# Mixture-of-experts loop of a cross-attention kernel: one tile at a time with the rows stationary, or units of two or three tiles with the weights stationary

## The chip, the cores and the metric

The kernel runs on one core of one Trainium2 chip. The metric is the device time of one execution in microseconds (us), lower is better. The core has five engines with instruction streams of their own: TensorE (PE; its weight loads are listed as PEld), VectorE (DVE), ScalarE (ACT), GpSimd (POOL) and SyncE (SP, which here only starts transfers). They meet in semaphores: an instruction ends with an increment, another engine waits until a count is reached.

## The reference

`x` is 4 batches of 512 rows of width 512, `ctx` has 512 rows for each batch. Everything is float32.

```
h = layernorm(x)
x = x + softmax(h @ ctx.T / sqrt(512), masked) @ ctx        # per batch
z = layernorm(x).reshape(2048, 512)
logits = z @ router.T                                       # 8 experts
gates  = softmax of the two largest logits of each row
for e in 8 experts:                                         # w_in[e]: 2048 x 512, w_out[e]: 512 x 1024
    a, b = split(z @ w_in[e].T)
    acc += gate[:, e] * ((silu(a) * b) @ w_out[e].T)
out = x + acc + bias
```

Each of the 2048 rows goes to two experts, so the experts have 4096 places to compute, 32 tiles of 128 rows if they divided evenly. The runs are rounded up to whole tiles for each expert, which gives 36 tiles with this input.

## The kernel before

All products of width 512 are made in three passes on split operands: a value is kept as HI, its copy in the matmul's own reduced float32 format ("fp32r" in the rows), and LO, the rest; `PASSES` is HI*HI, HI*LO, LO*HI. ScalarE makes the HI parts, VectorE and GpSimd the LO parts.

**Attention**, 16 tiles of 128 rows, one batch of context at a time (`slot`, `scores`, `read`). After each batch comes a second layernorm: `root` (ScalarE, a square root) and `root_out` (VectorE, five small steps) give `rstd`. The normalised rows are stored to `xn_rows` in DRAM (`store_rows`, by SP), and the residual with the bias goes to the output (`base_out`, by GpSimd).

**Routing**, a serial chain on VectorE (`step` waits after each instruction) with a few matmuls: the two largest logits, the position of each row within its expert, then one-hot tables (`lane_hot`, `tile_hot`) whose product (32 matmuls, L606) lists for every tile which row (`token_of`), which output row (`target_of`) and which gate (`gate_of`) each of its 128 lanes has. `plan` holds for each tile its expert, whether weights change, and whether it is live.

**Expert loop**, a hardware loop over up to 39 tiles, of which 36 are live. The hidden width of an expert is cut into `CHUNKS` = 4. Of a tile t:

- GpSimd gathers 128 rows by index from DRAM (`gather`, L412), two tiles ahead.
- PE turns them (`x_turn`, four 128x128 transposes, L484); ScalarE (`x_hi`, L821) and VectorE (`x_lo`, L1170) split them into `rowsT[0]`.
- `up(t, c)`, L626: 12 matmuls. The stationary operand is a 128x128 piece of the turned rows, the moving one 512 columns of `win`. The result has rows in partitions.
- ScalarE's `silu` (L826), VectorE's `product` (L1176); `g_turn(t, c)`, two more transposes on PE (L484); `g_hi` (L831, ScalarE) and `g_lo` (L1180, VectorE) split the result out of PSUM.
- `down(t, c)`, L644: 6 matmuls of 512 columns. After the fourth, VectorE multiplies by the gate (`y_out`, L1188) and GpSimd adds the 128 rows into the output in DRAM by index (L458).

When the expert changes, the new weights (6 MB, loaded by SP meanwhile) are split chunk by chunk as the last tile of the old expert leaves them: `win_split` and `wout_split` on ScalarE (L756), `win_lo` on VectorE (L1162), `wout_lo` on GpSimd (L396). In all other tiles each of these places holds a tiny copy (`sink_...`) that keeps the semaphore counts. The program order on PE is written out in `tile(t)`: other matmuls stand between each product and the matmul that uses it.

## Time and profile before

| | |
|---|---|
| median of 3 runs | 862.01 us (860.87 to 864.21) |
| span of the profiled execution | 860.2 us (1.8 below the median) |
| PE busy | 802.8 us, 93% |
| PE weight loads (PEld) busy | 659.5 us, 77% |
| VectorE / ScalarE / GpSimd busy | 396.0 / 318.6 / 323.7 us |
| mean granted TensorE clock | 0.968 of full speed |

The span runs from the first to the last instruction; no other time of the profiled execution is recorded, so sums are made against the span and 1.8 us are added to compare with the median. A busy time is the union of the instructions' durations, so PE at 93% means that some matmul was in flight, not that the array ran at its peak. A number in brackets behind a row is idle time of that engine just before it, with what ended it. Three stretches follow each other: attention (0 to about 160 us), routing (to 201.6 us, the first `up`) and the expert loop (to about 847 us), then the last transfer.

### The profile page before, as it was taken

The page shows a single profiled execution, that of the slowest core. Times are in us where ns is not written, and L with a number is a line of the kernel's source. Part 1 is how long each engine was busy: PE and PEld are TensorE (multiplying, and loading weights), DVE is VectorE, ACT ScalarE, POOL GpSimd, SP SyncE. Part 2 cuts the span into 40 slices and gives each one's busy share as a digit, 9 for nine tenths or more (in the row PEclk, how much of TensorE's full clock was granted, in tenths as well). Part 3 has the DMA queues.
Part 4 walks back from the last instruction along what each step waited for, and adds up shares of the span by engine and source line. Part 5 has one row for each costly group of instructions (what it writes and reads, how often), then busy time and mean ns, then how long its engine had stood idle before and what let it go on. Part 6 is the DMA issues. An engine that isn't in the chain of part 4 may idle for free.

```text
span 860.2 us, 17726 instructions
## 1 busy us (share of the span) xinstructions
PE 802.8 (93%) x3892; PEld 659.5 (77%) x3893; DVE 396.0 (46%) x826; ACT 318.6 (37%) x780; POOL 323.7 (38%) x371
## 2 busy tenths in 40 slices
PE   5899999349999999999999999999999999999993
PEld 5778788248888888888888888888888888888882
DVE  4786774995222723263452272222362227226321
ACT  3555647203222622262352262222352226226321
POOL 4335253724112551246272254112173126414621
PEclk9999999759999999999999999999999999999997
DMA  8523453403611281119145128111136122811211
GB/s 279 182 90 131 156 214 123 171 0 106 250 24 24 72 286 32 24 24 329 24 178 176 26 85 279 24 24 28 33 134 219 24 32 92 267 24 24 36 25 24
DMA packets 28512, 92.48 MB, mean 108 GB/s; under 512 B 3344, under 2 KB 3344, under 8 KB 24400
## 3 DMA queue, kind: packets, MB, share of 16 engines
q1 hardware_dynamic: 19104, 68.44, 21.6%
q0 software_dynamic: 9392, 23.86, 13.1%
q8 instruction: 6, 0.10, 0.0%
q14 instruction: 10, 0.08, 0.0%
HBM read 262.95 MB, written 18.09 MB: 327 GB/s over the span
## 4 chain that ended last, share of the span: by engine, by line
PE 85%; DVE 6%; issue 2%; POOL 1%; ACT 0%; DVEq 0%; ACTq 0%; POOLq 0%
PE bank L626 46%; PE bank L644 23%; PE bank L484 7%; PE bank L526 4%; PE bank L509 3%; PE bank L541 1%; DVE work L1070 1%; POOL wout L422 1%; DVE bn L890 0%; DVE resid L964 0%; PE bank L606 0%; DVE bn L968 0%; DVE probs L1152 0%; DVE rows L925 0%; DVE wout L1113 0%
## 5 line engine op out<-in xcount | busy, mean ns | idle before, releaser
L626 PE MATMUL bank<-win,rowsT 128*128 128x512 f32 x1740 | 430.4, 397 | 0.9 <-DVE rowsT L1170 0.9
L626 PEld LDWEIGHTS bank<-win,rowsT 128*128 128x128 f32 x1740 | 318.5, 188 | 64.2 <-DVE rowsT L1170 1.1
L644 PE MATMUL bank<-wout,gT 128*128 128x512 f32 x864 | 222.4, 399 | 0.0
L1176 DVE TENSOR_TENSOR work<-bank,work 128x256 f32<-128x256 f32 x145 | 61.3, 423 | 282.4 <-ACT work L826 277.3
L644 PEld LDWEIGHTS bank<-wout,gT 128*128 128x128 f32 x864 | 154.1, 188 | 33.1 <-DVE gT L1180 6.0
L826 ACT ACTIVATE work<-bank 128x256 f32<-128x256 f32 x145 | 56.0, 386 | 321.1 <-PE bank L626 321.1
L407 POOL COPY sink_pool<-ones 128x1 f32<-128x1 f32 x119 | 21.9, 188 | 284.7 <-ACT sink_act L811 280.8
L396 POOL TENSOR_TENSOR wout<-raw_out,wout 128x1024 fp32r<-128x1024 f32 x30 | 94.0, 3150 | 33.3 <-ACT wout L756 28.4
L1180 DVE TENSOR_TENSOR gT<-bank,gT 128x256 fp32r<-128x256 f32 x144 | 60.0, 417 | 60.4 <-ACT gT L831 60.4
L1162 DVE TENSOR_TENSOR win<-raw_in,win 128x2048 fp32r<-128x2048 f32 x28 | 72.7, 2596 | 22.7 <-ACT win L756 22.7
L831 ACT ACTIVATE gT<-bank 128x256 fp32r<-128x256 f32 x144 | 54.9, 381 | 71.5 <-PE bank L484 71.5
L458 POOL DMA_INDIRECT out<-probs,idx_to x36 | 57.4, 1595 | 55.1 <-DVE probs L1188 48.8
L352 POOL TENSOR_TENSOR win<-raw_in,win 128x512 f32 (+1 forms) x30 | 39.3, 1336 | 62.6 <-ACT win L685 62.5
L756 ACT ACTIVATE win<-raw_in 128x2048 fp32r<-128x2048 f32 x32 | 61.3, 1916 | 3.0 <-issue 3.0
L484 PE MATMUL bank<-ident,work 128*128 128x128 f32 x288 | 54.7, 271 | 0.0
L484 PEld LDWEIGHTS bank<-ident,work 128*128 128x128 f32 x288 | 40.0, 139 | 18.8
L412 POOL DMA_INDIRECT rows<-xn_rows,idx x38 | 38.3, 1009 | 33.1 <-POOL idx L447 30.8
L526 PE MATMUL bank<-win,wout 128*128 128x512 f32 (+1 forms) x192 | 49.7, 409 | 0.1
L811 ACT COPY sink_act<-ones 128x1 f32<-128x1 f32 x239 | 38.8, 190 | 26.3 <-issue 23.6
L509 PE MATMUL bank<-win,rowsT 128*128 128x512 f32 (+1 forms) x192 | 47.6, 397 | 0.0
L484 PE MATMUL bank<-ident,rows 128*128 128x128 f32 x220 | 33.9, 277 | 9.7 <-DVE rows L925 4.6
L509 PEld LDWEIGHTS bank<-win,rowsT 128*128 128x128 f32 x192 | 36.9, 192 | 7.8
(149 smaller groups left out, 632.2 us busy)
## 6 DMA issues: line engine op xcount, KB each, us to landing
raw_in<-w_in SPq DMA_DIRECT2D x152, 1024.0 KB
raw_out<-w_out SPq DMA_DIRECT2D x152, 512.0 KB
raw_in<-ctx_cols SPq DMA_DIRECT2D x4, 1024.0 KB, 5.4
raw_in<-ctx_rows SPq DMA_DIRECT2D x4, 1024.0 KB, 6.3
out<-resid POOLq DMA_DIRECT2D x4, 1024.0 KB, 5.1
xn_rows<-raw_out SPq DMA_DIRECT2D x14, 256.0 KB, 2.1
resid<-x SPq DMA_DIRECT2D x1, 2048.0 KB, 11.5
resid<-x SPq DMA_DIRECT2D x2, 512.0 KB, 3.8
```

The source lines that it names most:

```text
L396: return pool.tensor_tensor(wout[:, LO, c, :], raw_out[:, c, :], wout[:, HI, c, :], ALU.subtract)
L458: pool.indirect_dma_start(out, bass.IndirectOffsetOnAxis(idx_to[:], 0), probs[:, 0, :], None, compute_op=ALU.add).then_inc(y_added, 16)
L484: mm = pe.transpose(dst[:, k * P:(k + 1) * P], src[:, k * P:(k + 1) * P], ident[:])
L509: mm = pe.matmul(b_scores[j % 2][:], rowsT[j % 2][:, s, k, :], ctx_part(par, 0, v, k), start=False, stop=(m == 3 * KD))
L526: mm = pe.matmul(b_read[:], probsT[j % 2][:, s, k, :], ctx_part(par, 1, v, k), start=(m == 0), stop=(m == 3 * KM - 1))
L626: mm = pe.matmul(b_h[c][:], rowsT[0][:, s, k, :], win[:, v, c, k * CF:(k + 1) * CF], start=(m == 0), stop=(m == 3 * KD - 1))
L644: mm = pe.matmul(b_y[:], gT[c % 2][:, s, k, :], wout[:, v, c, k * D:(k + 1) * D], start=(c == 0 and m == 0), stop=(c == CHUNKS - 1 and m = ...
L756: return act.activation(dst[:, HI, c, :], raw[:, c, :], ACT.Copy)
L826: act.activation(silus[c % 2], b_h[c][:, 0:CG], ACT.Silu).then_inc(silu_done, 1)
L1162: dve.tensor_tensor(win[:, LO, c, :], raw_in[:, c, :], win[:, HI, c, :], ALU.subtract).then_inc(win_ready[c], 1)
L1176: dve.tensor_tensor(gated[c % 2], b_h[c][:, CG:CF], silus[c % 2], ALU.mult).then_inc(g_done, 1)
L1180: dve.tensor_tensor(gT[c % 2][:, LO, :, :].rearrange("p k q -> p (k q)"), b_gT[c % 2][:, 0:CG], gT[c % 2][:, HI, :, :].rearrange("p k q -> ...
```

## The change

- A pass of the expert loop is now a **unit** of two tiles, or three where the expert's last tiles are an odd number (`unit(u, n, e)`); an expert has at least two tiles. Each of the 8 experts owns 16 fixed places of 128 rows (`PLACES` = 128, `expert_at`), and `plan` is one word per unit. The loop has `UNITS` = 24 passes at most.
- `up(u, p, n, e)`: the hidden width is cut into 8 pieces p of 128. The weights are the stationary operand, the unit's turned rows the moving one, n*128 = 256 or 384 columns. The result has hidden features in partitions, so `g_turn` is gone. `silu`, `product`, `g_hi`, `g_lo` work on 384 columns in both kinds of unit; `g_lo` now reads two operands in SBUF.
- `down(u, p, n, e)` keeps its shape, 3 matmuls of 512 columns per tile and piece.
- Three tiles are gathered, turned and split per unit, in units of two as well. `y_out` writes three tiles, and GpSimd adds three blocks of rows, each add waiting until the one before has landed (`add_y`).
- The gates are no longer part of the one-hot product. They are written as 8 more columns behind each row of `xn_rows` (`dense`, 32 bytes for each of 2048 rows, one transfer by SP) and come with the gathered rows (`gates_in`). The first gather waits for that transfer. The one-hot table `tile_hot` is made by 32 instructions of 128x128.
- Routing's tables lie in `resid`, so VectorE waits for the last residual to have reached DRAM before it starts. The LO parts of `win` chunks 2 and 3, which GpSimd made at that point, are made by VectorE after `x_lo(0)`.
- The weight splits happen only where the expert changes, in halves, with no small copies in other units. Weight transfers are unconditional, one expert after the other.
- The square root of both layernorms is an Ln and an Exp on ScalarE and three steps instead of five on VectorE.

The core of the diff:

```
-            def up(t, c):
-                if c == 0:
-                    pe.wait_ge(xT_ready, t + 2)
-                pe.wait_ge(win_ready[c], t + 2)
-                pe.wait_ge(g_done, 4 * t + c + 1)
-                m = 0
-                for k in range(KD):
-                    for s, v in PASSES:
-                        mm = pe.matmul(b_h[c][:], rowsT[0][:, s, k, :], win[:, v, c, k * CF:(k + 1) * CF],
-                                       start=(m == 0), stop=(m == 3 * KD - 1))
-                        m += 1
-                mm.then_inc(h_ready, 1)
+            def up(u, p, n, e):
+                c, s = divmod(p, KS)
+                pe.wait_ge(xT_ready, NP * u + NP)
+                pe.wait_ge(win_ready[c], 2 * e + 2)
+                pe.sem_inc(order, 1)
+                pe.wait_ge(g_done, FB * u + p + 1)
+                for half in range(2):
+                    m = 0
+                    for k in range(KD):
+                        at_f = k * CF + half * CG + s * P
+                        for v, w in PASSES:
+                            mm = pe.matmul(b_h[p % 2][half][:, 0:n * P], win[:, w, c, at_f:at_f + P], xT[:, v, k, 0:n * P],
+                                           start=(m == 0), stop=(m == 3 * KD - 1))
+                            m += 1
+                    mm.then_inc(h_ready, 1)
...
+            def unit(u, n, e):
+                for p in range(FB):
+                    up(u, p, n, e)
+                    if p:
+                        down(u, p - 1, n, e)
+                x_turn(u + 1)
+                down(u, FB - 1, n, e)
...
+            def add_y(u, place, triple):
+                pool.wait_ge(y_added, 16 * NP * u + 16)
...
+                for j in range(NP):
+                    if j:
+                        pool.wait_ge(y_added, 16 * (NP * u + j) + 16)
+                        pool.sem_inc(order, 1)
+                    pool.wait_ge(y_copied, NP * u + NP + j + 1)
+                    pool.sem_inc(order, 1)
+                    pool.indirect_dma_start(out, bass.IndirectOffsetOnAxis(idx_to[:, j:j + 1], 0), y_rows[:, j, :], None,
+                                            compute_op=ALU.add).then_inc(y_added, 16)
...
+            pool.wait_ge(dense_stored, 16)
+            pool.wait_ge(tokens_ready, 2)
+            gather(0, 0)
+            for c in range(CHUNKS):
+                for k in range(KS):
+                    wout_lo(c, k, 0)
...
+            sp.wait_ge(dense_ready, 1)
+            sp.dma_start(xn_tiles[:, :, D:DX], dense).then_inc(dense_stored, 16)
...
+                act.activation(ve[:, 1, cols], ve[:, 0, cols], ACT.Ln).then_inc(rs_log, 1)
+                act.wait_ge(rs_log, r + 1)
+                act.activation(ve[:, 2, cols], ve[:, 1, cols], ACT.Exp, scale=-0.5).then_inc(rs_guess, 1)
...
+            def g_lo(u, p):
+                dve.wait_ge(gT_hi, FB * u + p + 1)
+                dve.tensor_tensor(gT[p % 2][:, LO, :], gated[p % 2], gT[p % 2][:, HI, :], ALU.subtract).then_inc(gT_ready, 1)
...
+            dve.wait_ge(out_based, 32)
+            for i in range(2):
+                dve.wait_ge(rest_based[i], 16)
```

On PE, one pass of the loop before, from `up(t, 1)` to `down(t, 3)` (rows that only handle registers are left out). `bank` is PSUM, `rowsT` the turned rows, `gT` the turned products.

```order
L626 MATMUL bank<-win,rowsT 128x512 x12
...
L484 MATMUL bank<-ident,work 128x128 x2
...
L626 MATMUL bank<-win,rowsT 128x512 x12
...
L484 MATMUL bank<-ident,work 128x128 x2
...
L644 MATMUL bank<-wout,gT 128x512 x6
...
L484 MATMUL bank<-ident,rows 128x128 x4
```

The same engine in the loop after, the start of a unit of three and, behind the dots, its end with the next unit's transposes. Here `turned` holds both the turned rows and the products, and the gathered rows lie in `resid`.

```order
L658 MATMUL bank0<-turned,win 128x384 x12
L658 MATMUL bank1<-turned,win 128x384 x12
...
L672 MATMUL bank4<-wout,turned 128x512 x3
L672 MATMUL bank5<-wout,turned 128x512 x3
L672 MATMUL bank6<-wout,turned 128x512 x3
...
L510 MATMUL bank7<-ident,resid 128x128 x4
...
L510 MATMUL bank0<-ident,resid 128x128 x4
L510 MATMUL bank1<-ident,resid 128x128 x4
```

The transposes between `up` and `down` are gone; the four of a tile's rows became twelve per unit, standing ahead of the unit's last `down`.

On VectorE, at the end of a unit in which the expert changes: product and `g_lo` of the last piece, a half of `win_lo`, the three `x_lo`, the last two halves and the three `y_out`.

```order
L1183 TENSOR_TENSOR resid<-bank3,resid 128x384
L1187 TENSOR_TENSOR turned<-resid,turned 128x384
L1164 TENSOR_TENSOR win<-raw_in,win 128x1024
...
L1170 TENSOR_TENSOR turned<-bank7,turned 128x4x128
...
L1170 TENSOR_TENSOR turned<-bank0,turned 128x4x128
...
L1170 TENSOR_TENSOR turned<-bank1,turned 128x4x128
L1164 TENSOR_TENSOR win<-raw_in,win 128x1024 x2
...
L1194 TENSOR_SCALAR resid<-bank4,gate_of 128x512
```

The next unit's first `up` waits for the third `x_lo`, which now stands behind a half of `win_lo` where the expert changes; before, one `x_lo` per tile stood in the middle of the pass.

## Rows read from the trace of the kernel before

**Rows 1.** Windows: busy us of each engine, then granted clock, DMA share, GB/s.

```profile
160.00:198.00 38.00, 13.33 (x62) 12.96 (x62) 35.40 (x54) 4.21 (x6) 19.05 (x9) 0.51 0.26 90
202.00:847.00 645.00, 645.00 (x3036) 524.88 (x3034) 245.82 (x507) 222.22 (x617) 231.55 (x290) 1.00 0.33 97
847.00:860.30 13.30, 0.00 (x0) 0.00 (x0) 0.81 (x2) 0.00 (x0) 1.78 (x3) 0.58 0.17 20
```

**Rows 2.** The page's costliest group: count, busy us, mean ns, idle before.

```profile
L626 PE MATMUL bank<-win,rowsT 128*128 128x512 f32 x1740 | 430.4, 397 | 0.9 <-DVE rowsT L1170 0.9
```

**Rows 3.** Timeline, VectorE's first instruction at the first and the last expert change.

```profile
281.94 2.29 DVE L1162 TENSOR_TENSOR win<-raw_in,win 128x2048 fp32r<-128x2048 f32 x1 [1.86 <-ACT win L756]
...
781.57 2.29 DVE L1162 TENSOR_TENSOR win<-raw_in,win 128x2048 fp32r<-128x2048 f32 x1 [1.87 <-ACT win L756]
```

**Rows 4.** Timeline of PE, start us, us: the same place of two tiles.

```profile
400.84 2.89 PE L626 MATMUL bank<-win,rowsT 128*128 128x512 f32 x12
...
418.67 2.89 PE L626 MATMUL bank<-win,rowsT 128*128 128x512 f32 x12
```

**Rows 5.** Timeline, PE's weight loads: logits (full clock), one-hot product (half clock).

```profile
156.34 1.86 PEld L541 LDWEIGHTS bank<-router,raw_out 128*128 128x128 f32 x16 [0.21 <-ACT raw_out L727]
...
184.05 3.49 PEld L606 LDWEIGHTS bank<-wout 128*128 128x128 f32 x16 [9.44 <-issue]
```

**Rows 6.** The page's group of `product`; the instructions of `x_hi` and `x_lo`.

```profile
L1176 DVE TENSOR_TENSOR work<-bank,work 128x256 f32<-128x256 f32 x145 | 61.3, 423 | 282.4 <-ACT work L826 277.3
L821 ACT ACTIVATE rowsT<-bank x37: 591/606/607, 200.2 to 840.3; 128x512 fp32r<-128x512 f32 x37
...
L1170 DVE TENSOR_TENSOR rowsT<-bank,rowsT x37: 690/693/693, 200.9 to 841.0; 128x512 fp32r<-128x512 f32 x37
```

**Rows 7.** Timeline, GpSimd and VectorE at an expert change.

```profile
293.07 7.99 POOL L396 TENSOR_TENSOR wout<-raw_out,wout 128x1024 fp32r<-128x1024 f32 x2 [4.07 <-ACT wout L756]
...
295.27 3.52 DVE L1162 TENSOR_TENSOR win<-raw_in,win 128x2048 fp32r<-128x2048 f32 x1
```

**Rows 8.** Timeline of routing.

```profile
159.62 0.28 DVE L1069 TENSOR_REDUCE rows<-bank 128x16 f32<-128x128 f32 x1
...
162.46 8.91 DVE L1070 TENSOR_TENSOR work<-work,rows 128x128 f32<-128x128 f32 x1
...
178.11 2.29 DVE L1113 TENSOR_TENSOR wout<-places,lane_ids 128x2048 fp32r<-128x2048 f32 x1
...
193.52 0.20 DVE L1141 TENSOR_SCALAR token_of<-bank 128x42 int32<-128x42 f32 x1 [0.79 <-PE bank L606]
...
195.02 1.07 POOL L412 DMA_INDIRECT rows<-xn_rows,idx  x1 [0.94 <-POOL idx L429]
...
201.60 5.74 PE L626 MATMUL bank<-win,rowsT 128*128 128x512 f32 x24 [0.89 <-DVE rowsT L1170]
```

**Rows 9.** The four stores of the residual (L368, `out<-resid`).

```profile
DMA to landing us min/median/max: 4.8/5.1/10.6
```

**Rows 10.** The page's DMA issues: KB each, us to landing.

```profile
rows<-xn_rows,idx POOLq DMA_INDIRECT x38, 3.4
out<-probs,idx_to POOLq DMA_INDIRECT x36, 4.9
...
router<-router_cols SPq DMA_DIRECT2D x1, 16.0 KB, 13.6
```

**Rows 11.** Timeline of one second layernorm in attention.

```profile
92.19 1.28 ACT L681 ACT_TABLE_LOAD   x1
...
96.73 0.65 PE L484 MATMUL bank<-ident,rows 128*128 128x128 f32 x4 [1.05 <-DVE rows L925]
```

**Rows 12.** Timeline, the last add.

```profile
848.94 1.59 POOL L458 DMA_INDIRECT out<-probs,idx_to  x1 [1.74 <-DVE probs L1188]
```

**Rows 13.** GpSimd's sequencer, passes without a tile, its last wait: duration ns, starts us.

```profile
L462 POOLq TENSOR_LOAD <-plan x3: 286/290/749, 849.1 to 851.5; - x3
...
L57 POOLq DRAIN  x1: 6324/6324/6324, 853.7 to 853.7; - x1
```

697 lines of the change are left out of this document (338 added, 359 removed).

## The prediction

> **What bounds the kernel now.** I read the windows by stage first, then the costliest groups, then the timeline of one tile. In the loop (202 to 847 us) PE is busy for the whole stretch at full clock, while VectorE, ScalarE and GpSimd are busy for 246, 222 and 232 of 645 us [rows 1]; the 1740 matmuls of `up` waited 0.9 us in all [rows 2]. So three quarters of the span is worth what PE's instruction stream costs. Routing (160 to 198 us) is different: PE 13 of 38 us at half clock, VectorE 35 [rows 1], a chain on VectorE and then on transfers. The last 13.3 us hold next to no work [rows 1]: the last add, and waiting.
>
> What one matmul costs is not its mean of 397 ns [rows 2], since they overlap. It is the distance between starts: 12 matmuls of 512 columns take 2.89 us, the last of them about 0.39, so (2.89 - 0.39)/11 = 0.227 us [rows 4]. 512 columns at 2.4 GHz are 0.213; 0.0137 us come on top of each. A tile repeats after 418.67 - 400.84 = 17.83 us [rows 4]. 72 matmuls are 16.34, so the 12 transposes and the changes between kinds cost 1.49, 0.124 each. The weight load in front of a matmul is hidden under the one before. Its floor shows where the moving side is 8 columns wide: (1.86 - 0.19)/15 = 0.111 us, and at half clock (3.49 - 0.33)/15 = 0.211 [rows 5].
>
> **Units.** Of seven expert changes the first is at 281.94 us, the last at 781.57 [rows 3]; by their distances (89.2, 53.5, 71.3, 124.9, 89.2, 71.4) over 17.83 and by the loop's two ends the experts have 5, 5, 3, 4, 7, 5, 4, 3 tiles, 36 in all. That makes 15 units: 9 of two tiles and 6 of three.
>
> **The loop, PE.** `up` has 192 matmuls per unit, of 256 or 384 columns, where two tiles had 96 and three had 144 of 512. The streamed columns are the same; what changes is how often the extra is paid, and that a load of 0.111 must hide under 0.107 us of streaming. No row has a 256-column matmul. Bounds: 0.111 (the load alone) and 0.135 (the load, 0.111, plus 0.0137 and some of the streaming uncovered). I take streaming plus the same extra: 0.107 + 0.0137 = 0.120 and 0.160 + 0.0137 = 0.174, nearest to the 512-column row, as these are the same instructions with fewer columns.
> - Unit of two: 192 x 0.120 = 23.1, `down` 48 x 0.227 = 10.9, 12 transposes 1.5: 35.5 us, against 35.7 for two tiles before. The 16 transposes of `g_turn` saved (2.0) are eaten by 96 more extras (1.3) and the third tile's 4 transposes (0.5).
> - Unit of three: 192 x 0.174 = 33.4, 72 x 0.227 = 16.3, 1.5: 51.2, against 53.5.
>
> **The loop, waits.** At a unit's end `up(u+1, 0)` needs the third `x_lo`. Counted from the end of `up(u, 7)`: `down(6)` 1.4 us, transposes to 2.9, three `x_hi` of 0.6 [rows 6] to about 3.9, one more `x_lo` of 0.69 [rows 6] to 4.7, while PE's last `down` ends at 4.0. 0.7 us stay open in a unit of two, and 1.2 in the two of them where half a `win_lo` stands ahead; in units of three both `down`s are longer and nothing is open. Nine units: 7 us, 0.7 each. Inside a unit the chain product, `g_hi`, `g_lo` has 384 columns: by 0.42 us for 256 in `product` [rows 6] about 0.55 each, ready 2.1 us after `up(p)` ends and needed after 4.3. Covered. ScalarE and VectorE stay under 3 us of work in each 4.3.
>
> Sum of the loop: 9 x 36.2 + 6 x 51.2 = 633 us. Before it was 847.0 - 201.6 = 645.4, with one idle `up` of a 37th tile. **-12 us** (bounds: at 0.111 for both kinds of extra about -30; at 0.135 +14).
>
> **A rule against it.** At an expert change VectorE's `win_lo`, two operands in SBUF, took 3.52 us instead of 2.29, and GpSimd's two `wout_lo` 7.99 [rows 7], while `x_lo`, with one operand in PSUM, never took over 0.693 in 37 times [rows 6]. `g_lo` had a PSUM operand and now has two in SBUF, so it can be held. I count how often that matters: `wout_lo` runs in 7 units, 5 of them of three tiles, where the slack is over 4 us; in the other two, 3 pairs of halves could overrun a slack of 2 us by about 0.5. Under 3 us, none in the sum. The Trainium skill, "SBUF — State Buffer", says that VectorE with two SBUF inputs and GpSimd take an exclusive lock on one port pair for the whole instruction; by that rule alone, with all 56 halves of `wout_lo` of about 1.2 us in front of a `g_lo` and nothing covering it, the sum would be 67 us worse. The trace agrees on the lock.
>
> **Attention.** Each batch's `root` loads a function table, 1.28 us, and later PE waits 1.05 for the normalised rows [rows 11]. One table now serves Ln and Exp, and two small steps of 0.2 go. PE's waits at that place are four like this one. **-4** (0 to -6).
>
> **Routing.** Term by term:
> - Start. VectorE began at 159.62 [rows 8]. Now it waits for the last residual, issued at 161.5, to land: 4.8 to 10.6 us [rows 9]. The store that is issued beside 2 MB of weights is this one, so near 10: start at 171, +11.5.
> - One step of VectorE took 8.91 us [rows 8] where its like takes 0.3, beside GpSimd's two splits of `win`; that work moves: -8.6.
> - Six small steps fewer: -0.9. One-hots and their matmuls took 193.5 - 178.1 = 15.4 [rows 8]; now 2 x 2.29, 32 of about 0.2 and 1.3 for the last matmuls, 12.3: -3.1.
> - The gates' store follows the one-hots: 2048 pieces of 32 bytes. Bounds: 3.4 us (a gather of 256 KB) and 13.6 (router, 512 such pieces, behind other loads) [rows 10]. I take 10, nearer the router, the only transfer made of such pieces. Then, as before, 1.1 us to the gather's issue [rows 8]; three gathers at 1.05, the last 3.4 to land [rows 10]; transposes, `x_hi`, `x_lo` and the clock-keeping matmuls 3.3. From the one-hot result to `up`: 19.9 instead of 201.6 - 193.4 = 8.2, +11.7. The plan, some 28 steps of 0.2, lies beside this.
>
> Together **+11** (0 with a gates' store of 3.4 us and an early residual; +20 with one of 17).
>
> **The end.** Before: the add starts 1.9 us after the last matmul, lands 4.9 later [rows 10, 12]. Now three adds, each issued 0.7 after the one before landed: the third at 1.9 + 2 x 5.6 = 13.1. GpSimd then walks through the passes without a unit, 24 - 15 = 9 instead of 3, at (851.5 - 849.1)/2 = 1.2 us [rows 13], and ends with a DRAIN of 6.3 us [rows 13]. Issue to DRAIN was 4.8; with six more passes 12.0. If the DRAIN has a length of its own: 13.1 + 12.0 + 6.5 = 31.6 instead of 13.2, +18. If it ends 6.2 after the last landing, +12. The only transfers that it could wait for had landed by 853.8, right after it began at 853.7, so I hold it for GpSimd's own length and take **+18**.
>
> **Sum.** 860.2 - 4 + 11 - 12 + 18 = 873 as span, 875 as median (+1.8).
>
> **Rivals.**
> 1. Narrow matmuls come cheaper, so it ends faster. Place: the 1728 matmuls of 256 columns. If the extra of 0.0137 is a share of the columns, or hidden when the array has little to stream, they run at 0.111 to 0.114, and 384 columns at 0.160 to 0.170: -16 to -31 more, 844 to 859. For it: at half clock weight loads stood exactly 0.211 apart, with no extra [rows 5]. Against: nothing full-speed shows it. It decides below about 0.111 us per 256 columns with the other terms as summed, or with a shorter end. The skill's page "TensorE: Matmul & The Clock Gate", section on the back-to-back gap, has N/2.4 + 2.5 ns; at 109 and 162.5 ns that gives -32. At 512 columns it says 216 where the trace has 227.
> 2. The short ends are short: gates stored in 3.4 us, DRAIN ended by the landing: -7 and -6, 862. For it: 64 KB is little. No measurable change.
> 3. The load isn't covered: 0.135 or more per 256 columns, +26 us, 901; with the load's whole 188 ns exposed it would be about 990. Against: loads do stand 0.111 apart.
> 4. The gates' store takes 17 us or more, or the boundary waits double: 882 to 890.
>
> **Chances.** Sum as worked out 45%; rival 1 22%; rival 2 15%; rival 3 5%; rival 4 13%. Slower than 866.3 (over 0.5%, about what this measurement can tell from no change) 58%; within it 18%; faster 24%. Range 850 to 893: rival 1's lower half and rival 3 stay outside. The sum's own range is 865 to 885.
>
> **What would show it.** Starts of 256-column matmuls 0.120 apart, of 384 0.174; units of 36.2 and 51.2 us; first `up` near 208; VectorE's routing from 171 with no long instruction; a third add 13 us after the last matmul. The prediction is wrong above all if 256-column matmuls are not at 0.120: each 0.01 us is 17 us.

## The result, and the profile after

| | before | after |
|---|---|---|
| median of the timed runs, us | 863.11 (860.87 to 865.07) | 899.02 (898.76 to 901.09) |
| ratio after / before, 95% interval | | 1.043 (1.041 to 1.046) |
| span of the profiled execution, us | 860.2 | 897.2 |
| first `up` / last matmul ends, us | 201.6 / 847.0 | 215.2 / 866.1 |

The changed kernel is 4.3% slower. The prediction had 875 us, range 850 to 893: slower was right, the size was not, and the time lies outside the range. Of the 24 us between the forecast span (873) and the measured one (897.2), 17.5 are in the loop, 3.8 in routing and 2.9 in attention.

Windows of the changed kernel (routing, loop, end; columns as in [rows 1]). In this and all later blocks rows between those shown are left out:

```profile
core 0: us, PE busy (x) PEld busy (x) DVE busy (x) ACT busy (x) POOL busy (x), PEclk, DMA share, GB/s
160.00:215.00 55.00, 21.06 (x88) 18.97 (x88) 35.26 (x99) 5.90 (x8) 14.87 (x14) 0.53 0.39 131
215.00:866.20 651.20, 633.77 (x3924) 589.62 (x3924) 271.50 (x400) 239.81 (x356) 210.18 (x187) 1.00 0.36 98
866.20:897.20 31.00, 0.00 (x0) 0.00 (x0) 2.07 (x3) 0.00 (x0) 4.74 (x3) 0.57 0.20 26
```

In the loop PE is busy for 633.8 of 651.2 us; in the kernel before it never waited [rows 1, 2]. The page's groups show where it waits now, and a group that was not there:

```profile
L658 PE MATMUL bank<-turned,win 128*128 128x256 f32 (+1 forms) x2880 | 427.7, 305 | 13.8 <-DVE turned L1170 8.5
L672 PE MATMUL bank<-wout,turned 128*128 128x512 f32 x864 | 220.9, 395 | 7.7 <-DVE turned L1187 7.7
L836 ACT ACT_TABLE_LOAD x15 | 19.2, 1283 | 41.2 <-PE bank L658 41.2
```

`up` (L658) waits 13.8 us, 9.4 of it at unit boundaries; `down` (L672) waits 7.7. The mean of 305 ns mixes two shapes, so the distance between starts is read from PE's timeline, one eighth of a unit of two (`up` and `down` of one piece) and one of a unit of three:

```profile
492.78 3.04 PE L658 MATMUL bank<-turned,win 128*128 128x256 f32 x24
495.65 1.55 PE L672 MATMUL bank<-wout,turned 128*128 128x512 f32 x6
...
379.11 4.35 PE L658 MATMUL bank<-turned,win 128*128 128x384 f32 x24
383.30 2.24 PE L672 MATMUL bank<-wout,turned 128*128 128x512 f32 x9
```

With the last of each taken off, as under [rows 4], (3.04 - 0.28)/23 = 0.120 us for 256 columns and (4.35 - 0.34)/23 = 0.174 for 384. Without waits a unit of two is 35.5 us and one of three 51.5. The price of the matmuls was right to 0.3 us a unit (51.2 was forecast for three tiles).

**A unit boundary.** Rows of the timeline, from `down(6)` of a unit of two to the next `up`:

```profile
480.42 1.55 PE L672 MATMUL bank<-wout,turned 128*128 128x512 f32 x6
481.33 0.52 ACT L841 ACTIVATE turned<-resid 128x384 fp32r<-128x384 f32 x1 [1.65 <-DVE resid L1183]
481.82 1.47 PE L510 MATMUL bank<-ident,resid 128*128 128x128 f32 x12
482.45 1.58 ACT L831 ACTIVATE turned<-bank 128x512 fp32r<-128x512 f32 x3 [0.60 <-PE bank L510]
483.04 1.64 PE L672 MATMUL bank<-wout,turned 128*128 128x512 f32 x6
483.08 1.89 DVE L1170 TENSOR_TENSOR turned<-bank,turned 128x512 fp32r<-128x512 f32 x3 [0.64 <-ACT turned L831]
485.54 2.17 PE L658 MATMUL bank<-turned,win 128*128 128x256 f32 x16 [0.86 <-DVE turned L1170]
```

The third `x_lo` ends at 484.97 and `up` starts 0.57 later. In between TensorE's sequencer, the part that issues its instructions, goes through those of L650 to L652, which only handle registers and semaphores: five, from 485.01 to 485.48. PE idles 0.86 us here, 1.27 behind the two units of two that end an expert, where half a `win_lo` stands ahead of the `x_lo`, and 0.18 behind a unit of three.

**A new expert.** Rows of the timeline from 447.20, where a unit of two opens an expert:

```profile
447.20 6.01 PE L658 MATMUL bank<-turned,win 128*128 128x256 f32 x48 [0.18 <-issue]
447.52 3.47 DVE L1164 TENSOR_TENSOR win<-raw_in,win 128x1024 fp32r<-128x1024 f32 x2 [0.89 <-ACT win L782]
448.61 3.52 POOL L430 TENSOR_TENSOR wout<-raw_out,wout 128x512 fp32r<-128x512 f32 x2 [1.65 <-ACT wout L782]
449.00 1.28 ACT L836 ACT_TABLE_LOAD   x1 [0.56 <-PE bank L658]
450.29 0.49 ACT L836 ACTIVATE resid<-bank 128x384 f32<-128x384 f32 x1
450.91 2.05 DVE L1194 TENSOR_SCALAR resid<-bank,gate_of 128x512 f32<-128x512 f32 x3
452.89 0.15 DVE L1177 COPY gate_of<-resid  x1
452.95 0.54 DVE L1183 TENSOR_TENSOR resid<-bank,resid 128x384 f32<-128x384 f32 x1
453.53 0.52 ACT L841 ACTIVATE turned<-resid 128x384 fp32r<-128x384 f32 x1 [2.75 <-DVE resid L1183]
454.09 0.56 DVE L1187 TENSOR_TENSOR turned<-resid,turned 128x384 fp32r<-128x384 f32 x1 [0.59 <-ACT turned L841]
454.79 0.47 PE L672 MATMUL bank<-wout,turned 128*128 128x512 f32 x1 [1.58 <-DVE turned L1187]
```

VectorE has two halves of `win_lo` (3.47 us together, beside GpSimd's `wout_lo`) and `y_out` (2.05) ahead of the first product, which therefore starts at 452.95, though its inputs were there at 450.8. `down(0)` stalls 1.58 us. So it is in each of the five units of two that open an expert behind another (1.41 to 1.59, 7.7 in all).

**Routing.** Rows of the timeline from the end of attention to the first `up`:

```profile
155.19 1.95 PE L567 MATMUL bank<-router,raw_out 128*128 128x8 f32 x16
171.28 0.29 DVE L1075 TENSOR_REDUCE rows<-bank 128x16 f32<-128x128 f32 x1 [12.66 <-DMA out<-resid]
193.86 0.29 DVE L1120 TENSOR_SCALAR token_of<-bank 128x128 int32<-128x128 f32 x1 [0.31 <-PE bank L634]
197.67 0.18 POOL L436 COPY idx<-token_of 128x3 int32<-128x3 int32 x1 [36.52 <-DMA xn_rows<-resid]
206.71 1.11 PE L510 MATMUL bank<-ident,resid 128*128 128x128 f32 x4 [1.77 <-DMA resid<-xn_rows,idx]
208.49 0.69 DVE L1170 TENSOR_TENSOR turned<-bank,turned 128x512 fp32r<-128x512 f32 x1 [2.20 <-ACT turned L831]
215.23 1.00 PE L658 MATMUL bank<-turned,win 128*128 128x256 f32 x3 [4.42 <-issue]
```

All data of unit 0 is there at 209.2, yet `up` starts at 215.23, and no semaphore is named ("issue"). The instructions of L691, the `Else` that leads to the code for a unit of two, on TensorE's sequencer (count, shortest/median/longest ns, first start, last start) show it:

```profile
L691 PEldq COMPARE_BRANCH  x21: 66/169/6214, 208.3 to 862.9; - x21
```

The first branch took 6.2 us, the typical one 0.17. While it lasted, from 208.32 to 214.54, the core's transfers included one packet of the queue 8, whose kind is `instruction` in the profile:

```profile
q8 instruction: 1, 0.02, 1.2%
```

This packet (16 KB) was on its way from 211.94 to 213.12 and the branch ended 1.42 us later.

**The end.** Rows of GpSimd's timeline, and the last long instruction of its sequencer:

```profile
868.00 1.61 POOL L462 DMA_INDIRECT out<-resid,idx_to  x1 [28.90 <-DVE resid L1194]
873.91 1.58 POOL L462 DMA_INDIRECT out<-resid,idx_to  x1 [4.30 <-issue]
879.87 1.55 POOL L462 DMA_INDIRECT out<-resid,idx_to  x1 [4.38 <-DMA out<-resid,idx_to]
...
L63 POOLq DRAIN  x1: 4772/4772/4772, 892.2 to 892.2; - x1
```

### The profile page after: what moved, and what is told of

Same layout as the page of the kernel before. It is cut to its first block, busy times and chain, and to the rows that moved or that the text cites. A ratio compares the mean times of both kernels' runs of the same rounds, so it can differ in the third digit from the quotient of the medians.

```text
span 897.2 us, 15302 instructions
## 1 busy us (share of the span) xinstructions
PE 797.4 (89%) x4788; PEld 728.2 (81%) x4789; DVE 418.3 (47%) x743; ACT 323.2 (36%) x513; POOL 299.6 (33%) x277
## 4 chain that ended last, share of the span: by engine, by line
PE 75%; DVE 8%; issue 5%; DMA 3%; ACT 2%; DVEq 1%; POOL 1%; POOLq 0%; ACTq 0%
PE bank L658 43%; PE bank L672 21%; PE bank L552 3%; PE bank L535 3%; PE bank L510 3%; PE bank L567 1%; DMA out<-resid 1%; DMA out<-resid,idx_to 1%; DVE turned L1170 1%; DVE resid L1194 1%; DVE wout L1111 1%; DMA resid<-xn_rows,idx 1%; DVE resid L969 1%; DVE wout L1108 1%; ACT turned L831 0%
## 5 line engine op out<-in xcount | busy, mean ns | idle before, releaser
L658 PEld LDWEIGHTS bank<-turned,win 128*128 128x128 f32 x2880 | 417.9, 191 | 27.7 <-issue 20.0
L658 PE MATMUL bank<-turned,win 128*128 128x256 f32 (+1 forms) x2880 | 427.7, 305 | 13.8 <-DVE turned L1170 8.5
L672 PE MATMUL bank<-wout,turned 128*128 128x512 f32 x864 | 220.9, 395 | 7.7 <-DVE turned L1187 7.7
L1183 DVE TENSOR_TENSOR resid<-bank,resid 128x384 f32<-128x384 f32 x120 | 66.8, 556 | 268.0 <-PE bank L658 259.3
L672 PEld LDWEIGHTS bank<-wout,turned 128*128 128x128 f32 x864 | 156.4, 188 | 35.8 <-issue 8.6
L462 POOL DMA_INDIRECT out<-resid,idx_to x45 | 73.6, 1635 | 283.5 <-DVE resid L1194 155.0
L841 ACT ACTIVATE turned<-resid 128x384 fp32r<-128x384 f32 x120 | 63.0, 525 | 220.4 <-DVE resid L1183 220.4
L430 POOL TENSOR_TENSOR wout<-raw_out,wout 128x512 fp32r<-128x512 f32 x64 | 95.7, 1519 | 134.5 <-ACT wout L782 134.4
L1187 DVE TENSOR_TENSOR turned<-resid,turned 128x384 fp32r<-128x384 f32 x120 | 70.3, 586 | 71.0 <-ACT turned L841 71.0
L1164 DVE TENSOR_TENSOR win<-raw_in,win 128x1024 fp32r<-128x1024 f32 x60 | 84.9, 1428 | 29.6 <-ACT win L782 29.6
L1170 DVE TENSOR_TENSOR turned<-bank,turned 128x512 fp32r<-128x512 f32 x48 | 30.3, 684 | 12.3 <-ACT turned L831 12.3
L836 ACT ACT_TABLE_LOAD x15 | 19.2, 1283 | 41.2 <-PE bank L658 41.2
L396 POOL TENSOR_TENSOR resid<-resid,raw_out 128x512 f32 (+1 forms) x16 | 23.8, 1510 | 23.7 <-ACT raw_out L746 16.8
## 6 DMA issues: line engine op xcount, KB each, us to landing
resid<-x SPq DMA_DIRECT2D x1, 2048.0 KB, 12.3
```

The source lines that it names most:

```text
L430: pool.tensor_tensor(wout[:, LO, c, half], raw_out[:, c, half], wout[:, HI, c, half], ALU.subtract).then_inc(wout_ready[c], 1)
L462: pool.indirect_dma_start(out, bass.IndirectOffsetOnAxis(idx_to[:, j:j + 1], 0), y_rows[:, j, :], None, compute_op=ALU.add).then_inc(y_add ...
L658: mm = pe.matmul(b_h[p % 2][half][:, 0:n * P], win[:, w, c, at_f:at_f + P], xT[:, v, k, 0:n * P], start=(m == 0), stop=(m == 3 * KD - 1))
L672: mm = pe.matmul(b_y[j][:], gT[p % 2][:, v, j * P:(j + 1) * P], wout[:, w, c, s * D:(s + 1) * D], start=(p == 0 and m == 0), stop=(p == FB ...
L836: act.activation(silus[p % 2], b_h[p % 2][0][:, 0:NQ], ACT.Silu).then_inc(silu_done, 1)
L841: act.activation(gT[p % 2][:, HI, :], gated[p % 2], ACT.Copy).then_inc(gT_hi, 1)
```

## The experiments

Unless said otherwise an edit is made on the changed kernel, and the ratio is to the kernel before, timed in the same rounds, with its 95% interval (changed kernel: 1.043, 1.041 to 1.046). "Loop" is from the first `up` to the end of the last matmul in the profiled execution (changed kernel: 650.9 us).

The theory: the loop lost to two waits that were priced too low, the boundary and VectorE's queue at a new expert. Rivals: the 15 table loads stand in the path; or a wait taken away only comes back at the next product. Times ahead of the loop scatter: in the 14 profiles of kernels with the changed attention, whose code there is the same, the late logits start between 152.6 and 159.8 us. The loop does not: in the four profiles (`silu_table`, `units_16`, `third_small`, `pool_bound`) where TensorE's loop has nothing taken from its waits it lasts 651.3 to 652.0 us. So the loop is compared by its own length.

**x_turn_early**

```
-                    if p:
+                    if p == FB - 1:
+                        x_turn(u + 1)
+                    if p:
                         down(u, p - 1, n, e)
-                x_turn(u + 1)
                 down(u, FB - 1, n, e)
```

> Edit: on TensorE the turn of the next unit's rows goes ahead of down(6), the last product but one, in place of behind it, so ScalarE's and VectorE's halves of the turned rows are made while down(6) and down(7) run. Theory A (the loop's loss is made of two waits that were priced too low: the one at each unit boundary for the third low half, and the one of down(0) behind VectorE's queue at a new expert): the boundary stall falls by about 0.6 us after each of the 9 units of two (ScalarE's second g_hi before it still holds the first high half) and by the 0.34 us after each unit of three, so 6 to 8 us in all, time about 892 us, loop about 644 us from 651. Rival (the boundary is held by g_hi and g_lo of the last quarter on the same two engines, not by the turn): the stall comes back at down(7) in the same size, time 899 us unchanged.

890.73 us, 1.035 (1.033 to 1.038); loop 643.8. The ordinary boundary's idle fell from 0.86 to 0.48 us and the stalls of `down(0)` from 7.7 to 4.3 in all, since VectorE's queue starts sooner too. The waits did not come back elsewhere, so the rival is out. Theory A in size; that half of the gain came at the new experts was not foreseen.

**wait_two**

```
-                pe.wait_ge(xT_ready, NP * u + NP)
+                pe.wait_ge(xT_ready, NP * u + (n if p == 0 else NP))
...
                 for half in range(2):
                     m = 0
+                    if p == 0 and half == 1 and n < NP:
+                        pe.wait_ge(xT_ready, NP * u + NP)
```

> Edit: the first matmul of a unit of two waits for the halves of two tiles only; the third tile's is waited for ahead of the second column half, 1.4 us later. Theory A: each boundary into a unit of two opens one low half (0.60 us) earlier, as far as its stall reaches, 8 boundaries, so 3.5 to 5 us less, time about 895 us. Rival (the boundary is set by TensorE's own register instructions between units, about 0.5 us that nothing overlaps, and by the turn, not by the third low half): under 1 us.

900.99 us, 1.046 (1.043 to 1.048); loop 653.8: nothing won, against theory A. Boundaries did open 0.4 us sooner, but `down(0)` at the new experts waits for VectorE, whose time did not move: its stalls grew to 2.0 us. What the boundaries gave (2.3 us in all) the stalls took back (2.3). On top, TensorE ran slower behind two of the five stalls. Windows of one of these two and of what follows, here and then in the changed kernel:

```profile
449.56:451.59 2.03, 0.01 (x2) 0.03 (x1) 1.41 (x5) 0.90 (x2) 1.36 (x1) 1.00 0.91 383
451.59:453.80 2.21, 2.21 (x7) 1.74 (x8) 1.00 (x2) 0.52 (x1) 0.26 (x1) 0.64 0.84 300
453.80:456.00 2.20, 2.20 (x13) 2.20 (x12) 0.00 (x0) 0.00 (x0) 0.00 (x0) 0.59 0.58 119
```

```profile
453.20:454.79 1.59, 0.01 (x1) 0.03 (x1) 0.97 (x3) 0.90 (x2) 1.37 (x1) 1.00 1.01 428
454.79:457.00 2.21, 2.21 (x13) 1.95 (x14) 1.00 (x2) 0.53 (x1) 0.25 (x1) 1.00 0.98 324
```

The column before the last two is the granted clock, 1.00 at 2.4 GHz and 0.50 at 1.2 GHz: 0.64 and 0.59 behind this idle of 2.03 us, so mostly the lower level. Behind the stall that ends at 744.4 (2.00 us) it was 0.80 and 0.50 in windows of 2.2 us. Behind the other three (2.03, 1.99, 1.99 us) it stayed at 1.00, as behind all five of 1.41 to 1.59 us in the changed kernel. The length of the idle alone does not tell which stall is followed by a fall. PE's busy time in the loop's products grew by 3.7 us, which covers the 2.9 us that the loop is longer; the two medians, 900.99 and 899.02, are not clearly apart (1.043 to 1.048 against 1.041 to 1.046).

**silu_table**

```
             x_hi(0)
+            act.activation(sink_act[:, 0:1], ones[:, 0:1], ACT.Silu).then_inc(table_loaded, 1)
             act.wait_ge(plan_ready, 1)
```

> Edit: one Silu on a single column ahead of the loop, so that the Silu table is loaded once there and not in front of the first Silu of each of the 15 units (1.283 us each, 19.2 us in all). Theory A (the loads are hidden: in most units down(0) has slack behind up(1), and at a new expert VectorE is the later one): time within 2 us of 899. Rival B (the load stands in the chain up(0), Silu, product, halves, down(0), so it is what down(0) waits for at the new experts): up to 5 times 1.28 = 6.4 us less, time about 892 us, and the 1.63 us stalls shrink to 0.35 us.

899.66 us, 1.044 (1.042 to 1.047); loop 651.3, the five stalls 1.35 to 1.59 us. Theory A: 19.2 us of table loads cost nothing. Rival B is out.

**win_lo_late**

```
                 x_lo(u + 1)
+                y_out(u)
                 if turn:
+                    opening(dve.snap(u + 1), expert_in(dve, after))
                     for k in range(KS):
                         win_lo(CHUNKS - 1, k, e + 1)
-                y_out(u)
+                else:
+                    with dve.If(live_in(dve, after) != 0):
+                        opening(dve.snap(u + 1), expert_in(dve, after))
```

`opening` is `gates_in`, `product(0)` and `g_lo(0)` of the next unit; a unit's own program then starts at its second product.

> Edit: VectorE's program is turned by one step: the gates' copy, the first product and its low half of the next unit come behind y_out and ahead of the two low halves of the last quarter of the next expert's first weights (win_lo(3), 3.5 us together). Nothing is left out. Theory A (VectorE's order at the expert change makes the 1.63 us stall of down(0) in the 5 units of two that open an expert): these 5 stalls go, 8.1 us less, time about 891 us. Rival B (the Silu table load is as late): product(0) starts at once after the Silu but that is late too, so only about 0.3 us of each stall goes, time about 898 us. Rival C (the low halves are needed sooner than thought, by up(6) or by the reload of the raw buffer): a new stall of TensorE at up(6), time not under 899 us.

890.68 us, 1.033 (1.031 to 1.035); loop 642.6, 8.3 less. All stalls of `down` are gone:

```profile
L672 PE MATMUL bank<-wout,turned 128*128 128x512 f32 x864 | 220.7, 395 | 0.0
```

Theory A. This is the wait that the prediction had not seen at all. Part of it is the exclusion between VectorE and GpSimd: moved to a place where GpSimd's `wout_lo` is over, two halves of `win_lo` took 2.35 us instead of 3.47. How much of the 8.3 us is this part, and how much the order alone, no run separates.

**double_first**

```
-                    with pe.If(triple_in(pe, now) != 0):
-                        unit(u, 3, e)
+                    with pe.If(triple_in(pe, now) == 0):
+                        unit(u, 2, e)
                     with pe.Else():
-                        unit(u, 2, e)
+                        unit(u, 3, e)
```

> Edit: TensorE's two variants of a unit change places in its program; the unit of two stands first and is entered without a jump, the unit of three is the one that is jumped to. The first unit here is one of two, the second one of three. Theory A (the 6.2 us branch ahead of the first unit is the fetch of code that is far off and not resident, paid once): the first up starts 4 to 4.5 us earlier, near 211 us, and the long branch shows up again at the second unit, where TensorE's sequencer reaches it only after the turned rows are ready, so 4 to 6 us are lost there: time within 2 us of 899. Rival (the fetch is long only because it falls in the stretch where the plan, the gathers and the weights use the DMA engines): it doesn't come back at the second unit, time about 895 us.

902.86 us, 1.049 (1.046 to 1.051), 2 us over theory A's bound. Rows of PE's timeline, at the place where the cost was and at the one where it went:

```profile
208.54 6.96 PE L658 MATMUL bank<-turned,win 128*128 128x256 f32 x48
217.28 2.68 PE L672 MATMUL bank<-wout,turned 128*128 128x512 f32 x6 [1.79 <-DVE turned L1187]
...
252.65 3.56 PE L658 MATMUL bank<-turned,win 128*128 128x384 f32 x10 [3.95 <-issue]
```

The first `up` starts 6.7 us sooner, 1.4 of it because routing began sooner in this profile, and the long branch is gone there (70 ns). Then `down(0)` waits 1.8 us for VectorE, which still makes the first expert's low halves, and the second unit, the first of three tiles, starts 3.95 us late and at half clock. Sooner at the start, the kernel is 2 us behind by the last matmul. The long branch of this run is not the one into the code for three tiles, which took 0.22 us at 251.66. It is the jump at the end of the first unit, over that code to the end of the loop: 3.31 us from 246.53. In this time the DMA queues of the core moved nothing but one packet of queue 8, the one with instructions:

```profile
DMA packets 1, 0.02 MB, mean 5 GB/s; under 512 B 0, under 2 KB 0, under 8 KB 0
...
q8 instruction: 1, 0.02, 1.8%
```

So the cost comes back where code is reached for the first time, outside the stretch in which the weights and the gathers use the DMA queues: theory A in kind, at about half the size in this branch. That the engine waits for instructions is borne out by all runs: the 14 profiles of the changed kernel and its variants have 16 branches of over a microsecond on TensorE in the loop (3.3 to 6.5 us), and each of them has a 16 KB packet of this queue in it, landing 1.3 to 1.6 us before the branch ends. The kernel before has no such branch. Its size differs by place: 5.7 to 6.5 us in the 11 cases directly ahead of the first `up`, 3.3 to 4.1 in the other five, so the rival may hold for the difference. Nor is every first jump long: the one at the end of the first unit of three took 0.17 us in the changed kernel. What decides it is not shown.

**units_16**

```
-    UNITS = 24
+    UNITS = 16
```

> Edit: the loop's bound is 16 passes in place of 24 (15 units are live for these inputs, so the results are the same; the bound would not hold for every routing). Theory A (after the last add was issued, POOL still goes through 9 dead passes of 1.24 us each, and the program ends behind them): 8 of them go, but the third add must land, about 5 us after its issue at 13.8 us behind the last matmul, so the part of the span behind the last matmul falls from 31.1 to 22 to 25 us, time 890 to 893 us. Rival (the end is set by the landing of the third add and POOL's drain, and the dead passes lie beside them): under 3 us. The planner's arrays shrink too, worth under 1 us ahead of the loop.

892.98 us, 1.035 (1.032 to 1.038). Eight of GpSimd's nine passes without a unit, the dead passes (9.9 us), went and DRAIN grew from 4.77 to 6.73, so the part behind the last matmul fell from 31.1 to 22.8 us. Theory A.

**third_small**

```
+                    if j == NP - 1:
+                        with pool.If(triple != 0):
...
+                        with pool.Else():
+                            pool.dma_start(sink_pool[0:16, 0:1], ones[0:16, 0:1]).then_inc(y_added, 16)
```

> Edit: in a unit of two the third add, which goes to the spare rows, is replaced by a copy of 16 words within the chip that signals the same semaphore. Theory A (the three adds of a unit stand behind each other with 5.9 us between issues, so the dummy one lengthens the end): the last add is gone, the copy takes about 2 us, and the part behind the last matmul falls by 3 to 4 us: time 895 to 896 us. In the loop nothing changes, since no unit waits for its adds there. Rival (the dead passes start when the copy is issued, but the end stands behind POOL's drain in any case): same gain; if the time stays at 899, the adds do not set the end.

901.47 us, 1.046 (1.044 to 1.049). The expectation was wrong at its root: the last unit is one of three tiles (51.7 us long), so its third add is real and the edit does nothing at the end. The run only shows that dummy adds inside the loop cost nothing.

**fixes** is `x_turn_early`, `win_lo_late`, `silu_table` and `units_16` together.

> Edit: four edits together: TensorE turns the next unit's rows ahead of down(6); VectorE takes the next unit's first product ahead of win_lo(3); the Silu table is loaded ahead of the loop; 16 passes. If the waits are the loop's whole loss and the first two overlap only where both shortened the 1.6 us stalls of down(0), the loop falls from 650.9 to 638 to 640 us, and the end by 6 to 9 us: time 878 to 881 us. If each took the same wait away, the loop stays at 642 us and the time at 884 us or above. The time of the kernel before, 862 us, is not reached in either case; what is left are the first branch, the serial adds and routing.

879.33 us, 1.021 (1.019 to 1.024); loop 638.8, as expected if the waits are the loop's loss. The stalls of `down(0)` are down to 0.2 us in all. Against the forecast loop of 633 some 6 us are left, of which the first unit's half clock is 1.6 and 0.3 in each unit of three 1.8; PE still idles at nine boundaries, 0.35 to 1.7 us each, 5.9 in all, where 7 were forecast.

**before_root**, on the kernel before:

```
-                act.activation(ve[:, 1, cols], ve[:, 0, cols], ACT.Sqrt).then_inc(rs_sqrt, 1)
+                act.activation(ve[:, 1, cols], ve[:, 0, cols], ACT.Ln).then_inc(rs_log, 1)
+                act.wait_ge(rs_log, r + 1)
+                act.activation(ve[:, 2, cols], ve[:, 1, cols], ACT.Exp, scale=-0.5).then_inc(rs_sqrt, 1)
```

> Edit, on the kernel before: only its reciprocal square root takes the changed form (Ln and Exp on ScalarE from the table that the softmax uses, two small steps of VectorE fewer); everything behind it is as before. The prediction gave the attention stretch -4 us for this and for no table load in it; the changed kernel has -1.15 up to its first late logits. Theory A (a table load is mostly hidden by the score products, only the last link, 1 us at some of the roots, is open, and Ln adds a step of about 0.2 us): attention 1 to 1.5 us shorter, time 860 to 861 us against about 861.3. Rival (the root is worth its 4 us, and something else in the changed kernel takes 3 us back): 857 to 858 us.

862.13 us, 1.000 (0.998 to 1.002), which excludes the rival's 4 us and cannot tell 1 us from nothing. PE's wait at three of the roots went from 1.05 to 1.08 us down to 0.62 to 0.69, at the last from 0.99 to 0.84, so the change was worth 0.4 at a root, not the whole table load of 1.28: theory A. (The late logits start at 155.94 instead of 156.34, a difference far inside the scatter.)

**fixes_small** repeats the edit of `third_small` on `fixes`, the copy now ahead of the second add.

> Edit, on the kernel of run fixes: in a unit of two the third add is a copy of 16 words that goes out right behind the first add, and the second add waits for both, so one link of 5.9 us is gone from the chain at the end (in run third_small the copy stood in the third add's place and waited for the second add's landing like it, and nothing was won). Theory A (the end is a chain of adds, each issued when the one before has landed): part behind the last matmul 22.9 to 17 us, time 873 to 874 us. Rival (POOL's last instruction, which took 6.7 us in run fixes and 4.8 us with the 9 dead passes ahead of it, ends at a time of its own): under 3 us.

878.07 us, 1.019 (1.016 to 1.022), the end 23.7 us long against 22.9. It rests on the same misreading of the last unit and says nothing on the chain of adds.

**fixes_branch**, on `fixes` (and two `win_lo` of the first expert behind the first product):

```
             def unit(u, n, e):
+                with pe.If(u == 0):
+                    x_turn(0)
+                    keep_clock(7)
...
-            x_turn(0)
-            keep_clock(7)
             pe.wait_ge(plan_ready, 1)
```

> Edit, on the kernel of run fixes: TensorE reads the plan and branches to the unit's code before it turns the first unit's rows (the turn stands inside the unit, behind a branch on the unit's number being zero), so that a fetch of far code runs while the gathers are in flight; and VectorE takes the first product of unit 0 ahead of its last two win_lo. Theory A (the branch costs about 6 us wherever the code is first reached, by fetching): it now begins near 202 us and is over near 208 us, the turn of the rows follows, first up near 211 us instead of 214.1; the new branch costs up to 0.2 us at each of 14 boundaries: time 877 to 879 us against 879.3. Rival (the 6 us is the sequencer's wait for something in the data, as the gathered rows): the branch grows to last until about 212 us, and the first up comes near 216 us, time 881 us or more.

877.44 us, 1.019 (1.016 to 1.022), not clearly apart from `fixes`. L693 is here the branch to the variants, first in the window 200 to 215, then in 240 to 310:

```profile
L693 PEldq COMPARE_BRANCH  x1: 4000/4000/4000, 202.9 to 202.9; - x1
L693 PEldq COMPARE_BRANCH  x3: 66/219/3646, 247.6 to 302.4; - x3
```

It runs in full while the gathers are in flight and the rows are not there, which rules out that the branch waits for them. The last rows are ready at 211.3 and `up` starts at 212.3, 1.0 us later; in `fixes` it is 6.3 us (207.8 and 214.1). But a second long one (3.6 us) appeared, the jump at the end of the first unit of three, where the next `up` then stalled 3.3 us, and each boundary has 0.26 us more for the added branch: loop 642.5. Won at one place, lost at others.

**fixes_all** joins `fixes`, `fixes_small`, `fixes_branch` and a bound of GpSimd's loop read from the planner.

> Edit: all of run fixes, fixes_small and fixes_branch together, but with the bound of 24 passes back and POOL's loop ended by the number of units in use, read from the planner, in place of a fixed number of passes (so that it holds for every routing that the changed kernel takes). If the gains add up: 879.3 - 5.9 (add) - 1 to - 2 (branch) - 1.2 (POOL's one dead pass) = 870 to 872 us, still 9 to 11 us over the kernel before. Rival: the other engines' 9 dead passes of about 1.2 us now end last, at 11 us behind the last matmul; this would hide less than 2 us of the gain.

881.54 us, 1.023 (1.021 to 1.025), 10 us over the expectation: of its three additions one does nothing, one takes back what it gives, and the last only shortens the dead passes that `fixes` had already lost.

**before_bound**, on the kernel before, and **pool_bound**, the same on the changed kernel:

```
-            with pool.Fori(0, SLOT_TILES) as t:
...
-                with pool.If(live != 0):
-                    tile(t)
+            used = pool.snap(pool.value_load(in_use[0:1, 0:1], min_val=1, max_val=SLOT_TILES))
+            with pool.Fori(0, used) as t:
+                tile(t)
```

> Edit, on the kernel before: POOL's loop over tiles is ended by the number of tiles in use, read from the planner, so its three dead passes (849.1 to 852.9 us) go. By the five ends seen so far, POOL's last instruction ends 8.9 us after the last add is issued when it starts 1.1 to 2.2 us behind it, and 11.1 us after in the kernel before, where it starts 4.7 us behind it. Theory A (the last instruction waits for the landing and then for a fixed rest): 2.2 us less, time near 859.3 us, ratio 0.997. Rival (6.3 us is its own length in this kernel): 3.6 us less, ratio 0.996; or no change, if the loop's bound in a register costs a pass as much as the dead ones did.

> Edit, on the changed kernel: the same, POOL's loop over units ends with the units in use, so its 9 dead passes go; TensorE, VectorE and ScalarE keep their 24 passes. Theory A (as in run units_16, the end is 8.9 us behind the third add's issue): 8 to 9 us less, time 890 to 892 us, with no bound that depends on the inputs. Rival (the other engines' dead passes, which end about 11 us behind the last matmul, or a slower pass through a register's bound in the loop): less than 6 us.

before_bound: 857.99 us, **0.995 (0.993 to 0.997)**, faster than both kernels. pool_bound: 890.92, 1.031 (1.028 to 1.035). Their last instructions, in that order:

```profile
L57 POOLq DRAIN  x1: 7394/7394/7394, 847.9 to 847.9; - x1
```

```profile
L63 POOLq DRAIN  x1: 7917/7917/7917, 884.5 to 884.5; - x1
```

The last add is issued at 847.18 and 883.54. DRAIN's start and end behind that issue: 0.7 and 8.1 (before_bound), 0.9 and 8.9 (pool_bound), 2.2 and 8.9 (units_16), 4.7 and 11.0 (before), 12.3 and 17.1 (after). It ends 8 to 9 us behind the last add whenever it starts soon, and otherwise lasts 4.3 (third_small) to 4.8 us; the kernel before, in between, fits neither exactly. In before_bound this gives 2.9 of the 4.7 us between the two spans; the other 1.9 are there before the edit can act, as the late logits already start at 154.4 instead of 156.3, inside the scatter named above. Theory A had 2.2 us and ratio 0.997, its rival 3.6 and 0.996; the interval does not decide between them, but it does exclude that nothing changed. pool_bound is 8.1 us under the changed kernel (899.02), as theory A had it.

**fixes_bound** is `x_turn_early`, `win_lo_late`, `silu_table`, `wait_two` and `pool_bound`.

> Edit: TensorE's early turn, VectorE's first product ahead of win_lo(3), the Silu table ahead of the loop, POOL's loop ended by the units in use (24 passes elsewhere), and now also the first matmul of a unit of two waiting for two tiles' halves only, which by itself gave nothing (run wait_two: boundaries 0.4 us shorter, stalls of down(0) at new experts 0.4 us longer). Theory A (that gain was taken back by VectorE's queue at new experts, which is gone here): the loop falls by 0.3 to 0.4 us at 5 to 8 boundaries, from 638.8 to 636 to 637 us, time 876 to 878 us. Rival (what is left at a boundary, 0.35 to 0.49 us, is TensorE's own register instructions, and the halves are there): 879 us, unchanged.

876.79 us, 1.016 (1.013 to 1.019); loop 637.8. Only one boundary got shorter by the second wait (1.30 to 0.70); the others stayed at 0.35 to 0.49. So with the halves made early, what is left of an ordinary boundary is TensorE's own instructions between units: the rival holds for it. The time lies in theory A's range all the same, and only 1.1 us of it is the loop; against `fixes` the two intervals overlap. Against the kernel before, this profile has its first `up` 12.8 us later, a loop 7.6 us shorter and an end 9.7 us longer: the units do pay in the loop, and what was built around them costs more than that.

## Why the prediction was wrong

| term | forecast | measured |
|---|---|---|
| attention | -4 | -1.15 (scatter of single profiles: several us) |
| routing, late logits to first `up` | +11 | +14.8 |
| loop | -12 | +5.5 |
| end | +18 | +17.9 |

**The failed step is "The loop, waits".** It gave 7 us. Measured are 9.4 at boundaries and 7.7 at new experts, 1.6 of half clock in the first unit, and 3.7 more, mostly at the edges of these 19 idles (an idle counts only from the modelled end of the last matmul, 0.16 us behind its share of the stream). With 1.8 us more of matmuls in the units of three this is the 17.9 us between 633 and 650.9. Three things failed in it:
- It counted from the third `x_lo` to `up` with nothing between; there is 0.57 us with five instructions of the sequencer, paid in full behind each unit of two and in part (0.18) behind one of three.
- It followed VectorE's queue only into the wait for `x_lo` and looked at each quarter by its own chain ("Covered"). It did not lay out what stands ahead of the first product at an expert change: `win_lo` 3.5, `y_out` 2.05. "A rule against it" looked for the port's lock in front of `g_lo` and found slack; the lock acted one place earlier, on `win_lo`. Of the two halves at 447.52 the first took 1.22 us alone and the second 2.32 beside `wout_lo`. The Trainium skill, "SBUF — State Buffer", section "Who interferes with whom", has a VectorE instruction with two SBUF inputs and a GpSimd instruction that reads SBUF exclude each other; the trace agrees (3.47 against 2.35 us for the two halves), and it cost TensorE a part of 7.7 us, not the 67 of the rule taken to its end.
- The table load in each unit was not expected; `silu_table` shows it was harmless.

Rival 4 had the direction, "the boundary waits double", but at 882 to 890 us it too left out the wait at new experts.

`x_turn_early` and `win_lo_late` take 7.1 and 8.3 us of it away one by one, and 12 together with two edits that do not touch the loop's waits.

**The matmuls** were right: 0.120 and 0.174, units of 35.5 and 51.5. The main rival, cheaper narrow matmuls, is out, and so is the dearer one.

**Routing**: the sum was 3.8 off, with errors both ways. VectorE started at 171.28 (forecast 171) and had no long instruction. The gates' store took about 4 us from its issue (193.58) to GpSimd's copy at 197.67, not 10 (-6), as rival 2 had it. One-hots and their matmuls took 14.0 instead of 12.3, the last gather 5.1 us instead of 3.4 to land, the turn ran at half clock, and on top came the first branch, 6.2 us, which no row of the kernel before shows: 215.23 against 208, the forecast first `up`, at which the data was in fact nearly there (209.2).

**Attention**: mis-sized. It took PE's whole wait at each of four roots for the table load's; `before_root` shows that 0.4 us of each went, 1.4 in all. The 1.15 between the two profiles agrees, but by luck: it is smaller than the scatter there.

**The end** was right in its sum: third add 13.8 us behind the last matmul (13.1), 9 dead passes of 1.24 (1.2). DRAIN took 4.8 instead of 6.3, and this offset the rest. Neither reading of it was right. In all profiles it ends no sooner than 8.1 us behind the issue of the last add and never takes less than 4.3; why, no run shows.

## What to carry to other kernels

When one operand becomes stationary and work is cut into larger units, count the matmuls, then lay out for each unit boundary every engine's queue in order: the unit's first product waits for whatever its engine still owes to the last unit, and it is ordering, not work, that costs (`win_lo_late`: 1% for one move). Code for a second variant is not free: a first jump over it cost 3.3 to 6.5 us here, while instructions were fetched, and changing the variants' places moved the cost. Passes without work on the engine that ends last are worth removing first: ending one loop at the number of tiles in use beat both kernels, by 0.5% the one before.

## What the runs showed of the hardware

- A jump over a variant's code held TensorE for 3.3 to 6.5 us in 16 cases, once or twice per run, early in the loop, each with a 16 KB packet of the instruction queue in it; the other jumps into and over the variants took 0.07 to 0.22.
- Behind two of five idles of 1.99 to 2.03 us TensorE's granted clock fell to its lower level for a few microseconds (0.64 and 0.59, 0.80 and 0.50 in windows of 2.2 us); behind the other three, and behind five of 1.41 to 1.59, it stayed at 1.00.
- GpSimd's DRAIN took 4.3 to 7.9 us, 7.4 or more where it began within 1.2 us of the issue of an indirect add.
- Indirect adds that wait for each other are issued 5.7 to 6.0 us apart.
- A half of `win_lo` (two operands in SBUF) took 1.22 us alone and 2.32 beside GpSimd's `wout_lo`.
